# Row sums written back to PSUM, and transposes that wait for the scaling of their bank

### What is the reference?

```
# x, adj: (16, 512, 512) float32; 4 experts, each a 512 x 512 matrix
top1 = argmax(mean_rows(x) @ router_w + router_b)         # one expert per batch
out  = adj @ (x @ W[top1])                                # per batch
y    = batch_norm(out) over all rows that chose an expert # gamma, beta per expert
z    = x + relu(y)
z    = (z - mean(z)) / sqrt(var(z) + 1e-5)                # over the last axis
```

### What was edited?

L729 writes relu + x into the PSUM bank that it reads, no longer into the slot of x. The squares and both final scalings read the bank, and the scalings write the slot. A transpose of batch j into a bank waits until the scaling of batch j-2 has read it: chunks 0 to 2 for VectorE's (`fin_done`), chunk 3 for ScalarE's (`fin_a`). Before, it waited for L729 of batch j-2.

```diff
             def final(j, q):
                 act.wait_ge(nmr_done, j + 1)
                 ...
-                    nc.scalar.activation(y, y, ACT.Identity, bias=nmr[q][:, c:c + 1],
+                    nc.scalar.activation(y, bank[C * q + c][:, :], ACT.Identity, bias=nmr[q][:, c:c + 1],
                                          scale=rs[q][:, c:c + 1]).then_inc(fin_a, 1)
...
-                    nc.scalar.activation(squares[c], slot(X0 + j, c), ACT.Square, bias=s1[q][:, c:c + 1], scale=-float(H),
+                    nc.scalar.activation(squares[c], bank[C * q + c][:, :], ACT.Square, bias=s1[q][:, c:c + 1], scale=-float(H),
...
-                    nc.vector.scalar_tensor_tensor(slot(X0 + j, c), bank[C * q + c][:, :], 0.0, slot(X0 + j, c), ALU.max,
+                    nc.vector.scalar_tensor_tensor(bank[C * q + c][:, :], bank[C * q + c][:, :], 0.0, slot(X0 + j, c), ALU.max,
                                                    ALU.add, accum_out=s1[q][:, c:c + 1]).then_inc(summed, 1)
...
-                    nc.vector.tensor_scalar(slot(X0 + j, c), slot(X0 + j, c), nm[q][:, c:c + 1], rs[q][:, c:c + 1],
+                    nc.vector.tensor_scalar(slot(X0 + j, c), bank[C * q + c][:, :], nm[q][:, c:c + 1], rs[q][:, c:c + 1],
                                             ALU.add, ALU.mult).then_inc(fin_done, 1)
...
                 for n in range(C):
-                    if not first:
-                        pe.wait_ge(summed, C * (j - 2) + n + 1)
+                    if not first and n < FIN_DVE:
+                        pe.wait_ge(fin_done, FIN_DVE * (j - 2) + n + 1)
+                    elif not first:
+                        pe.wait_ge(fin_a, FIN_ACT * (j - 2) + n - FIN_DVE + 1)
```

More of the change, by code:

```diff
@@ L472, in rows_last @@
                     act.wait_ge(summed, C * (B - 1) + c + 1)
-                    nc.scalar.activation(squares[c], slot(X0 + B - 1, c), ACT.Square, bias=s1[1][:, c:c + 1],
+                    nc.scalar.activation(squares[c], bank[C + c][:, :], ACT.Square, bias=s1[1][:, c:c + 1],
                                          scale=-float(H), accum_out=ssq[1][:, c:c + 1]).then_inc(sq_done, 1)
@@ L757, in _ @@
                 dve.wait_ge(rs_done, B - 1 + c + 1)
-                nc.vector.tensor_scalar(slot(X0 + B - 1, c), slot(X0 + B - 1, c), nm[1][:, c:c + 1], rs[1][:, c:c + 1],
+                nc.vector.tensor_scalar(slot(X0 + B - 1, c), bank[C + c][:, :], nm[1][:, c:c + 1], rs[1][:, c:c + 1],
                                         ALU.add, ALU.mult).then_inc(fin_done, 1)
```

### Where does the old version spend its time?

The page is one execution under the profiler, slowest core; times in us unless marked ns, Lnnn a source line. Parts: engine busy times, 40 slices in busy tenths (PEclk is TensorE's granted clock), DMA queues, the critical chain, the costliest instruction groups (busy, mean ns, idle before and its releaser), DMA issues.

```text
span 445.4 us, 6847 instructions
## 1 busy us (share of the span) xinstructions
PE 401.1 (90%) x1896; PEld 335.6 (75%) x1896; DVE 359.4 (81%) x827; ACT 242.2 (54%) x492; POOL 127.2 (29%) x160
## 2 busy tenths in 40 slices
PE   6999999999999999999999999999999996564640
PEld 6887788888888888888888888888888886453640
DVE  1878698687878787787878787878787589999996
ACT  3926254545454545454545454545452527899995
POOL 0040334040404040404040303030300006999960
PEclk9999999999999999999999999999999999989885
DMA  7740644525252524252525242525202859899988
GB/s 192 287 184 1 227 163 177 180 104 188 95 188 94 188 94 188 94 188 94 188 94 188 94 188 94 188 94 188 94 0 94 303 217 351 323 408 425 425 366 295
DMA packets 13837, 84.05 MB, mean 189 GB/s; under 512 B 1921, under 2 KB 1921, under 8 KB 4225
## 3 DMA queue, kind: packets, MB, share of 16 engines
q1 hardware_dynamic: 11520, 67.14, 40.1%
q0 software_dynamic: 2304, 16.78, 10.7%
HBM read 67.14 MB, written 16.78 MB: 188 GB/s over the span
## 4 chain that ended last, share of the span: by engine, by line
PE 77%; DVE 16%; issue 3%; DMA 1%; ACT 1%; SPq 0%; DVEq 0%; POOLq 0%; POOL 0%
PE bank L766 26%; PE bank L767 25%; PE bank L768 25%; DVE arena L729 7%; DVE arena L744 6%; DMA arena<-adj_t_dram 1%; DVE arena L670 1%; DVE alo L502 1%; DVE junk L556 1%; PE bank L773 0%; DVE xlo L502 0%; DVE tlo L541 0%; ACT router_w_rows L473 0%; DVE row_stats L737 0%; ACT arena L450 0%
## 5 line engine op out<-in xcount | busy, mean ns | idle before, releaser
L766 PE MATMUL bank<-ahi,xhi 128*128 128x512 f32 x256 | 101.8, 398 | 2.6 <-DVE alo L502 2.6
L767 PE MATMUL bank<-alo,xhi 128*128 128x512 f32 x256 | 100.4, 392 | 0.0
L768 PE MATMUL bank<-ahi,xlo 128*128 128x512 f32 x256 | 100.3, 392 | 0.0
L766 PE MATMUL bank<-thi,whi 128*128 128x512 f32 x240 | 93.5, 389 | 0.0
L767 PE MATMUL bank<-tlo,whi 128*128 128x512 f32 x240 | 93.4, 389 | 0.0
L768 PE MATMUL bank<-thi,wlo 128*128 128x512 f32 x240 | 93.4, 389 | 0.0
L259 POOL DMA_DIRECT2D arena<-w_dram x16 | 9.2, 578 | 266.4 <-issue 266.4
L379 ACT ACTIVATE thi<-bank 128x512 fp32r<-128x512 f32 x64 | 37.8, 598 | 79.3 <-PE bank L768 78.7
L541 DVE TENSOR_TENSOR tlo<-bank,thi 128x512 fp32r<-128x512 f32 x64 | 43.5, 688 | 29.2 <-ACT thi L379 29.2
L502 DVE TENSOR_TENSOR xlo<-arena,xhi 128x512 fp32r<-128x512 f32 x64 | 42.5, 718 | 30.1 <-ACT xhi L342 22.7
L368 ACT ACTIVATE whi<-arena 128x512 fp32r<-128x512 f32 x60 | 32.9, 620 | 56.6 <-DMA arena<-w_dram 56.6
(11 more groups left out here) (96 smaller groups left out, 543.1 us busy)
## 6 DMA issues: line engine op xcount, KB each, us to landing
arena<-x_dram SPq DMA_DIRECT2D x31, 1024.0 KB, 5.3
arena<-w_dram POOLq DMA_DIRECT2D x16, 1024.0 KB, 5.1
arena<-adj_t_dram SPq DMA_DIRECT2D x15, 1024.0 KB, 4.9
out_dram<-arena SPq DMA_DIRECT2D x13, 1024.0 KB, 8.2
out_dram<-arena SPq DMA_DIRECT2D x12, 256.0 KB, 3.2
arena<-x_dram SPq DMA_DIRECT2D x2, 256.0 KB, 6.2
arena<-adj_t_dram SPq DMA_DIRECT2D x2, 256.0 KB, 7.0
arena<-x_dram SPq DMA_DIRECT2D x1, 512.0 KB, 8.7
```

Of the source, the lines that this page charges most:

```text
L766: nc.tensor.matmul(dst, shi, mhi, start=start, stop=False)
L767: nc.tensor.matmul(dst, shi, mlo, start=False, stop=False)
L768: return nc.tensor.matmul(dst, slo, mhi, start=False, stop=stop)
```

### What were the times without the change?

| | |
|---|---|
| time, median of 3 | 445.1 us (444.6 to 446.14) |
| profiled execution | 447.27 us, span 445.4 us |
| last stage, first L729 to the end | 371.95 to 445.4 us |
| busy in 400 to 408 us, of 8.00 | VectorE 8.00, GpSimd 7.87, ScalarE 7.30, TensorE 3.47 |
| L729, relu + x, 128x512 | 64 of 673 ns, one starts every 0.61 us in a row block |
| L744, scaling on VectorE, 128x512 | 45: 530 / 558 / 1072 ns (min / median / max) |
| L307, batch norm on GpSimd, 128x512 | 56: 762 / 770 / 1062 ns |
| 16 transposes of a batch (L908) | 1.96 us from 408.01 us; 3.53 us from 412.63 us |
| granted TensorE clock, 400 to 408 us and 408 to 416 us | 1.00 and 0.79 |
| DMA from 400 to 408 us | 425 GB/s |

### What was predicted before the run?

VectorE set the old pace, 4.23 us per batch; a ring of waits was to replace it: twelve turns of 5.3 us cost 12.9 us, the tail about 0.5, so 13.4 on 445.1 gives 458.5 us, range 452.5 to 465.0.

### Did it help?

New time over old: 1.034, so slower.

The changed kernel takes 460.41 us (459.96 to 461.27) against 444.85 us (444.08 to 446.14) before: 3.4% slower, ratio 1.034 with a 95% interval of 1.0319 to 1.0361. The profiled execution took 460.42 us, with a span of 458.6 us.

What follows compares the result with a forecast made beforehand.

Steps and rivals of the forecast that it cites:

- the ring of waits: Last stage: batch norm, GpSimd's bias, ScalarE's scaling and four transposes wait on each other; 5.0 to 5.9 us a turn, say 5.3.
- VectorE's pace: Last stage: VectorE stays at 4.23 us per batch; scaling from PSUM about 0.61 us, a few tenths more per batch at most.
- The prediction's sum: Last stage: twelve turns of 5.3 us against VectorE's 4.23 give 12.9 us, plus about 0.5 in the tail: 13.4 us.
- the tail: End of the last stage, after batch 14's last chunk: about 0.5 us more.
- the first turn: Start of the last stage: ends with batch 2, transposed at about 381.8 us; twelve turns follow.
- The ring's terms: One turn: affine 3.03 to 3.52 us, small operations 0.31, scaling 0.82, four transposes 0.6 to 1.1, semaphores 0.25.
- The other side: Last stage: GpSimd's bias comes early, no ring closes, VectorE keeps 4.23 us or less: 444.5 us; within 0.3% had chance 0.03.

### Why was the prediction right?

**The direction, the time and the ring of waits held; VectorE's pace did not.** The prediction was 458.5 us, from a ring of waits. The transposes of a batch end with chunk 3. That chunk waits for ScalarE's scaling two batches back; the scaling needs a bias that GpSimd makes only behind its next batch norm, and that batch norm waits until the batch in between is transposed. The kernel took 460.41 us, 15.6 us over the 444.85 us before. In the trace the batch norms of GpSimd, which had run ahead before, each wait 1.75 to 2.21 us for the transposes, and follow each other every 5.31 us (11 turns in 58.37 us). The prediction had 5.3 us.

**The main cause of the measured outcome** is that a PSUM bank is free for the next transposes only after the scaling, and no longer after the row sum. The pace per batch went from 4.28 to 5.29 us, and what sets it is the ring through chunk 3. The later waits alone, with every operand left in SBUF, made the kernel 26 us slower (471.43 us). With chunk 3's wait put back to the row sum it took 454.97 us: that one wait is worth 16.5 us there. In the changed kernel, with chunk 3 left in SBUF and its old wait, the time fell to 456.33 us, and with GpSimd's bias made ahead of its batch norm to 456.66 us: there the closed ring is worth 4 to 5 us, and the other 10 to 11 us stay, on the next limit: VectorE with its slower scalings and with transposes that come late.

**The step that missed is VectorE's own pace.** The prediction called the change to VectorE small and expected about 0.61 us for a scaling from PSUM. It takes 0.80 us (median), one starting every 0.72 us, where from SBUF the median was 0.56 us, one starting every 0.46 us when undisturbed. The row sums written to PSUM start 0.65 us apart and not 0.61, and the read of the accumulator takes 142 ns and not 77. With the ring open, a batch still takes 4.93 us, not the 4.23 us at which the prediction left VectorE, and 10 to 11 of the 15.6 us remain. So the prediction's sum is right in size since the ring is the slower of two new limits, not since the ring is the only one. That the missed cost stayed hidden behind the ring is luck. The prediction's sum, 12 turns of 5.3 us against a VectorE that stays at 4.23 us, would have promised nearly the whole loss back to whoever opens the ring.

What the 4.93 us are made of can be read from starts, in the changed kernel with chunk 3 left in SBUF. From the last row sum of a batch to the first of the next there were 2.36 us on average before (batches 2 to 13; 1.95 to 2.98), now 2.76, +0.41 for the three scalings. It would be +0.8 against the 1.95 us of an undisturbed batch: before, GpSimd's batch norms slowed many of the scalings (see the last section), and that part is gone. From a batch's first row sum to its last there were 1.92 us, now 2.16, +0.24: in part the dearer operations (0.65 for 0.61 us), in part transposes that come behind the scalings and at a lower clock. How the 0.24 us divide was not tried alone. Twelve batches of 0.65 us, 1.3 us in the tail and 0.3 us at the start give 9.4 us; the spans differ by 454.7 - 445.4 = 9.3.

The Trainium skill, "VectorE: DVE Perf Modes", section "Why PSUM operands drop a tier", says that a PSUM operand leaves an fp32 operation at one element per cycle, since the two-element mode needs both SBUF read ports. The trace agrees in direction: 803 ns from PSUM against 544 ns from SBUF for the same shape, the latter the median in the kernel with the later waits alone.

**The tail was mis-sized too**: 0.5 us expected, 1.5 measured (14.4 against 12.9 us behind batch 14's last row sum). Two groups of three scalings lie there with nothing to hide them, and each takes 2.25 us and not 1.45. Everything ahead of the tail came out as added up: the prediction had 12.9 us up to batch 14's last chunk, counted from where the stage starts, and it measured 12.8 (twelve batches 12.2, the first turn 0.6).

**The ring's terms held, with the batch norm at the low end and the clock at both.** The batch norm took 3.02 us (expected 3.03 to 3.52), the two small operations 0.31, ScalarE's scaling 0.78 (expected 0.82). For the steps from engine to engine the prediction put 0.25 us, for which it had no row; the turns here have about 0.3. Its terms add up to 6.0 us at the upper end, where it wrote 5.9; nothing hangs on that. A turn of 5.09 us, from 423.81 to 428.90 us, has its four transposes in 0.66 us; one of 5.55 us, from 402.19 to 407.74, in some 1.15 us. The granted clock was 0.50 from 400 to 408 us, the lower of its levels (1.2 GHz of 2.4), and 0.87, mostly the upper, from 424 to 432 us. From 384 to 440 us it was 0.71 on average, and 0.88 before. In both stretches TensorE did 4 or 12 transposes at a time with idle stretches of 0.3 to 1.5 us between, so what decided the level is not shown.

**The other side**, GpSimd's bias early enough for the ring not to close, did not happen. Even with the bias made early, by a change of GpSimd's order, the kernel took 456.66 us, not the 444.5 us that the prediction gave for it.

### What carries over to other kernels?

Moving the release of a buffer behind a later consumer is a new edge in the graph of waits: follow it through each engine's program order until it comes back to itself, and add up one turn. Then price the next limit as well, with the operands as they will be: the ring and the engine at work are two floors, and opening one leaves the time on the other. A control of a reordering is worth its run; here making GpSimd's bias early, an order that looked free, cost 11.7 us in the kernel before.

### What did the runs show of the hardware?

VectorE's scaling from SBUF to SBUF and GpSimd's operation on SBUF slow each other when they overlap. Undisturbed they take about 544 and 770 ns (medians in the kernel with the later waits alone); where GpSimd's order put them on each other in every batch, the medians were 990 and 927 ns, and 445.4 us became 457.1. The durations by line of that kernel, the one before with GpSimd's bias made early:

```profile
L744 DVE TENSOR_SCALAR arena<-arena,row_stats x45: 534/990/997, 376.7 to 447.8; 128x512 f32<-128x512 f32 x45
...
L307 POOL TENSOR_SCALAR arena<-arena,scale_shift_of_batch x56: 767/927/937, 373.1 to 440.3; 128x512 f32<-128x512 f32 x56
```

The Trainium skill, "SBUF — State Buffer", section "SBUF: two separate sides", has the two engines share one port pair, locked for a whole instruction by whichever starts first, when VectorE's operation is in a two-port mode. The trace agrees in part. A scaling grows by 0.45 us and a batch norm by 0.16 us per chunk. But four batch norms take 3.02 us undisturbed and three scalings 1.45 us, 4.5 us end to end; laid on each other, both are done within 3.50 us. So neither is shut out for the whole of the other's duration. In the kernel before, the phase was kind: in every other batch the scalings paid little or nothing (1.38 us for three in the chain, against 2.08 us in the batches between).

A scaling that reads PSUM is out of this conflict: 803 and 772 ns, with maxima of 809 and 781, however they overlap. That is the larger part of why the full change (460.41 us) is 11 us faster than its waits alone (471.43 us): the batch norm in the ring takes 3.02 us and not 3.68, about 8 us in 12 turns. The rest goes with TensorE's clock, whose mean from 384 to 440 us was 0.71 and not 0.53. The dearer operand shortened the ring. ScalarE gained a little from PSUM: its squares took 688 ns and not 707, its scaling 777 and not 800 (medians).
